# The edge sort of a graph layer: a running count replaced by comparisons within a row, and sort chunks interleaved with node tiles

### What is the reference?

```python
xn = _layernorm(x)
gathered = edge_val[:, None] * xn[edge_col]          # 50000 edges; edge_row = src, edge_col = dst
support = segment_sum(gathered, edge_row, 3125)
gnn = relu(concatenate([xn, support], axis=1) @ W + b)
x = x + gnn + mix(xn)
x = x + ffn(_layernorm(x))
```

### What was edited?

- The fold of the flags into half as many columns goes; TensorE counts from the 20 columns of every chunk of `member`, which now lie with the column outside and the chunk inside.
- The running count goes, and with it ScalarE's cast of the flags. Its place is taken by 19 comparisons of the edges' tiles within a chunk (`same`), summed by 19 matmuls, and by 25 matmuls over the flags times the base of their group (`prod`, now one float16 array made in five steps).
- These sums are made ahead of the node tiles. Six node tiles (`AHEAD`) then run ahead of chunk 0, and after each of the chunks 0 to 18 comes one of the other 19.
- VectorE splits the places of the first two chunks off first (`slots(0, 2)`), and does the other 18 after chunk 0's one-hot matrices and the scatter's offsets.
- GpSimd no longer adds the bias to `ACC` in 25 steps; VectorE does so at once after the scatters. The last scatter of each chunk takes `KL` = 80 rows instead of 128. The loads of the mixing weights stand between the stores of `y`.
- The one-hot matrices and the chunk's matmuls are as they were.

```diff
-BIAS = (12, 18)
+AHEAD = 6
+KL = KG - (GCOL - 1) * 128 + 2
@@ TensorE
-            pe.wait_ge(e_half, 1)
-            for c in range(KC // 2):
-                mm = nc.tensor.matmul(ps[0:T, 0, 0:NT * NK], ident_b[0:T, 0:T], fold1[:, :, c], start=(c == 0), stop=(c == KC // 2 - 1))
+            pe.wait_ge(e_mem, 1)
+            for c in range(KC):
+                mm = nc.tensor.matmul(ps[0:T, 0, 0:NT * NK], ident_b[0:T, 0:T], member[:, :, c, :], start=(c == 0), stop=(c == KC - 1))
             mm.then_inc(e_cnt, 1)
+            pe.wait_ge(e_pairs, 1)
+            for d in range(1, KC):
+                lo = NK * d if d > 1 else 0
+                nc.tensor.matmul(ps[0:T, 3, lo:EC], ident_b[0:T, 0:T], same[:, d - 1, lo:EC], start=(d == 1), stop=False)
...
+            for u in range(5):
+                pe.wait_ge(e_prod, u + 1)
+                for t in range(5 * u, 5 * u + 5):
+                    mm = nc.tensor.matmul(ps[0:T, 3, 0:EC], ident_h[0:T, 0:T], prod[:, t, :, :].rearrange("p c k -> p (c k)"),
+                                          start=False, stop=(t == NT - 1))
+            mm.then_inc(e_slot, 1)
...
-            turn(0)
-            for t in range(NT):
+            def tile(t):
                 if t + 1 < NT:
                     turn(t + 1)
                 nodes(t)
-                if t in (17, 18, 20, 21, 22):
-                    sum_slots((17, 18, 20, 21, 22).index(t))
-
+
+            turn(0)
+            for t in range(AHEAD):
+                tile(t)
             for k in range(NK):
                 pe.wait_ge(e_hot, k + 1)
...
                 mm.then_inc(e_mm, 1)
+                if AHEAD + k < NT:
+                    tile(AHEAD + k)
@@ ScalarE
-            act.wait_ge(e_mem, 1)
-            nc.scalar.activation(rank, member, ACT.Copy).then_inc(e_cast, 1)
...
             for k in range(NK):
                 stage_out(k)
+                if AHEAD + k < NT:
+                    tile(AHEAD + k)
@@ GpSimd
-            for t in range(BIAS[0]):
-                add_bias(t)
...
             for k in range(NK):
                 pool.wait_ge(e_stage, k + 1)
                 for g in range(GCOL):
-                    pool.indirect_dma_start(io["rec_d"], bass.IndirectOffsetOnAxis(didx[:, GCOL * k + g:GCOL * k + g + 1], 0),
-                                            stage[:, k, g, :], None).then_inc(e_scat, 16)
+                    m = 128 if g + 1 < GCOL else KL
+                    pool.indirect_dma_start(io["rec_d"], bass.IndirectOffsetOnAxis(didx[0:m, GCOL * k + g:GCOL * k + g + 1], 0),
+                                            stage[0:m, k, g, :], None).then_inc(e_scat, 16)
@@ VectorE
+            for d in range(1, KC):
+                pair_ = V.tensor_tensor(same[:, d - 1, NK * d:EC], tile_c[:, NK * d:EC], tile_c[:, 0:EC - NK * d], ALU.is_equal)
+            pair_.then_inc(e_pairs, 1)
...
+            for u in range(5):
+                V.tensor_tensor(prod[:, 5 * u:5 * u + 5, :, :], member[:, 5 * u:5 * u + 5, :, :],
+                                ebase.rearrange(tk, t=NT)[:, 5 * u:5 * u + 5, :].unsqueeze(2).to_broadcast([T, 5, KC, NK]),
+                                ALU.mult).then_inc(e_prod, 1)
...
-            V.tensor_tensor_scan(rank_f, rank_f, member_f, 0.0, ALU.add, ALU.max).then_inc(dve_step, 1)
...
+            slots(0, 2)
             for k in range(NK):
...
                 if k == 0:
                     v.wait_ge(e_offs, 1)
-                    V.tensor_reduce(dest, gcmp, AX, ALU.add).then_inc(e_first, 1)
+                    chain(V.tensor_reduce(dest, gcmp, AX, ALU.add))
+                    chain(V.tensor_tensor(dest, dest, keep, ALU.mult))
+                    V.tensor_tensor(didx.rearrange("p (k g) -> p k g", k=NK), dest, spare, ALU.add).then_inc(e_dest, 1)
+                    slots(2, NK)
+                if k == 2:
+                    block_tiles()
+
+            v.wait_ge(e_scat, 16 * NK * GCOL)
+            V.tensor_tensor(ACC, ACC, bg[0:T, :].unsqueeze(1).to_broadcast([T, NT, C]), ALU.add).then_inc(acc_init, 1)
```

More of the change, by code:

```diff
@@ L171, in build @@
         mean_, var_ = [cut(NT)[0:T, :] for _ in range(2)]
-        rank = A[0:T, 0:NT * EC].rearrange("p (t c) -> p t c", t=NT)
-        member = A[0:T, NT * EC:NT * EC + NT * EC // 2].bitcast(BF16).rearrange("p (t c) -> p t c", t=NT)
+        prod = A[0:T, 0:NT * EC // 2].bitcast(F16).rearrange("p (t c k) -> p t c k", t=NT, c=KC)
+        cut = cutter(A[:, NT * EC // 2:])
+        same = cut((KC - 1) * EC // 2, BF16)[0:T, :].rearrange("p (s n) -> p s n", s=KC - 1)
+        tile_c = cut(EC // 2, BF16)[0:T, :]
+        pc = cut(EC)[0:T, :]
+        e_q = cut(EC // 2, BF16)[0:T, :]
+        member = A[0:T, NT * EC:NT * EC + NT * EC // 2].bitcast(BF16).rearrange("p (t c k) -> p t c k", t=NT, c=KC)
         cut = cutter(A)
@@ L181, in build @@
         w_e, src_f, tile_f, e1 = [cut(EC)[0:T, :] for _ in range(4)]
-        fold1 = S[0:T, 0:NT * NK * KC // 4].bitcast(BF16).rearrange("p (n c) -> p n c", c=KC // 2)
         zero = S[:, 3750:3750 + SPARE // BQ * GE * NF // 2]
-        cut = cutter(A[:, 15000:])
-        prod = [cut(1000, F16)[0:T, :].rearrange("p (t c) -> p t c", c=EC) for _ in range(2)]
         cut = cutter(A[:, 15000:])
@@ L194, in build @@
         staged = cut(NK * GCOL * GE * NF // 2)
-        ebase, enext = staged[0:T, 0:NT * NK], staged[0:T, NT * NK:2 * NT * NK]
+        ebase = staged[0:T, 0:NT * NK // 2].bitcast(F16)
         stage = staged.bitcast(BF16).rearrange("p (k g n) -> p k g n", k=NK, g=GCOL)
@@ L210, in build @@
         cut = cutter(R)
-        tile_b = cut(EC // 2, BF16)[0:T, :]
         bits_a, bits_b = [cut(EC, I32)[0:T, :] for _ in range(2)]
@@ L223, in build @@
         pa, pb = [cut(EC)[0:T, :] for _ in range(2)]
-        e_q = cut(EC // 2, BF16)[0:T, :]
         e_p = bn[0:T, 40:40 + EC // 2].bitcast(BF16)
@@ L228, in build @@
         ng, gcum, gcum2, gfirst, koff, delta = [cut(NT * NK) for _ in range(6)]
-        pc = gcum[0:T, 0:EC]
         tot_b = cut(NT * NK // 2, BF16)[0:T, :]
         lval = cut(GCOL)
-        dest, over_, spare = [cut(NK * GCOL).rearrange("p (k g) -> p k g", k=NK) for _ in range(3)]
+        dest, over_, spare, keep = [cut(NK * GCOL).rearrange("p (k g) -> p k g", k=NK) for _ in range(4)]
         ktot = cut(NK)
@@ L311, in build @@
         ft_ready, f2_ready = sem("ft_ready"), sem("f2_ready")
-        e_tile, e_mem, e_cast, e_field = sem("edge_tiles"), sem("edge_members"), sem("edge_members_cast"), sem("edge_fields")
-        e_bits, e_offs, e_first = sem("edge_bits"), sem("edge_offsets"), sem("edge_first_rows")
-        e_half, e_cnt, e_totb, e_pre = sem("edge_folded"), sem("edge_counts"), sem("edge_counts_copied"), sem("edge_prefixes")
+        e_tile, e_mem, e_pairs, e_field = sem("edge_tiles"), sem("edge_members"), sem("edge_pairs"), sem("edge_fields")
+        e_bits, e_offs = sem("edge_bits"), sem("edge_offsets")
+        e_cnt, e_totb, e_pre = sem("edge_counts"), sem("edge_counts_copied"), sem("edge_prefixes")
         e_groups, e_small = sem("edge_groups"), sem("edge_tile_totals")
@@ L370, in _ @@
                 sp.dma_start(y_t[:, t, :], ybuf[t % YB]).then_inc(y_out[t % YB], 16)
[L372 to L380, removed]
+                if t == AHEAD + 4:
+                    sp.wait_ge(etile_ready, 1)
+                    sp.dma_start(tile_row[0:1, :], etile_i).then_inc(tile_row_in, 16)
+                    sp.wait_ge(e_dest, 1)
+                    sp.dma_start(wq, io["w_qT"].rearrange("(k p) c -> p k c", p=128)).then_inc(ld_w, 16)
+                    sp.dma_start(dw, io["w_dw"]).then_inc(ld_w, 16)
+                    sp.dma_start(gamma, io["bn_gamma"]).then_inc(ld_w, 16)
+                    sp.dma_start(beta, io["bn_beta"]).then_inc(ld_w, 16)
+                    sp.dma_start(wres, io["w_resT"].rearrange("(k p) c -> p k c", p=128)).then_inc(ld_w, 16)
+                    sp.dma_start(bres, io["b_res"].partition_broadcast(T)).then_inc(ld_w, 16)
+            sp.wait_ge(e_scat, 16 * NK * GCOL)
+            sp.dma_start(recs_raw.rearrange("p q e f -> p q (e f)"),
+                         io["rec_d"][0:SPARE, :].rearrange("(q p g) n -> p q (g n)", q=4, p=BQ)).then_inc(recs_in, 16)
             sp.wait_ge(bd_zeroed, 1)
@@ L384, in _ @@
                              io["w_pwT"].rearrange("k (j a c) -> k j a c", j=OC, a=4)[:, :, a, :]).then_inc(ld_bd, 16)
-            sp.wait_ge(e_scat, 16 * NK * GCOL)
-            sp.dma_start(recs_raw.rearrange("p q e f -> p q (e f)"),
-                         io["rec_d"][0:SPARE, :].rearrange("(q p g) n -> p q (g n)", q=4, p=BQ)).then_inc(recs_in, 16)
             sp.dma_start(b2f, io["b2"]).then_inc(b_in, 16)
@@ L462, in _ @@
             pool.wait_ge(pool_c, 7)
+            l3 = lval.unsqueeze(1).to_broadcast([128, NK, GCOL])
+            for g in range(GCOL):
+                P.tensor_scalar(gcmp[:, :, g, :], gfirst_k, lval[:, g:g + 1], None, ALU.is_le)
```

(146 more changed lines are left out.)

### What does the profiler show before the change?

How to read it: one execution, slowest core, us unless ns; L and a number is a source line. 1 busy time by engine, 2 the same in 40 slices (tenths; PEclk the granted TensorE clock), 3 DMA queues, 4 the chain that set the end, 5 groups by cost and what they waited for, 6 DMA issues and landing times.

```text
span 1329.7 us, 20049 instructions
## 1 busy us (share of the span) xinstructions
PE 1098.3 (83%) x5473; PEld 834.2 (63%) x5474; DVE 745.1 (56%) x1504; ACT 615.1 (46%) x1551; POOL 745.7 (56%) x683
## 2 busy tenths in 40 slices
PE   3889994999578777788777758459999999999996
PEld 0345552555366566566555426449999999999995
DVE  8977661666467877777877567562223223223220
ACT  3651111555876767766865451423333333333331
POOL 3787886777777777777777760113333333333331
PEclk9995555999788889988997755569999999999998
DMA  6111001333333333333333388842222222222221
GB/s 157 43 54 50 8 8 36 106 106 105 105 103 102 104 102 101 104 104 100 103 103 101 101 132 250 300 129 33 33 40 33 32 40 32 32 40 32 32 40 17
DMA packets 65708, 108.13 MB, mean 81 GB/s; under 512 B 16397, under 2 KB 47346, under 8 KB 65634
## 3 DMA queue, kind: packets, MB, share of 16 engines
q0 software_dynamic: 33792, 73.36, 23.8%
q1 hardware_dynamic: 28182, 30.14, 7.4%
q10 hardware_dynamic: 3660, 3.80, 0.9%
HBM read 88.77 MB, written 18.47 MB: 81 GB/s over the span
## 4 chain that ended last, share of the span: by engine, by line
PE 66%; DVE 12%; issue 9%; DMA 7%; POOL 2%; ACT 2%; DVEq 2%; ACTq 0%; POOLq 0%
PE ps L734 15%; PE ps L745 15%; PE ps L606 10%; PE ps L585 7%; DMA arena_c<-y_d,arena_e 5%; PE ps L615 5%; PE ps L653 4%; DVE arena_c L1184 4%; PE ps L563 3%; POOL arena_c L510 2%; PE ps L684 1%; PE ps L638 1%; PE ps L724 1%; PE ps L691 1%; ACT arena_e L825 1%
## 5 line engine op out<-in xcount | busy, mean ns | idle before, releaser
L510 POOL DMA_INDIRECT arena_c<-y_d,arena_e x440 | 431.2, 980 | 140.3 <-issue 85.6
L606 PE MATMUL ps<-arena_c,arena_e 128*125 128x256 f32 x880 | 288.1, 448 | 123.9 <-DVE arena_c L1184 62.2
L606 PEld LDWEIGHTS ps<-arena_c,arena_e 128*125 128x125 f32 x880 | 168.4, 213 | 225.0 <-issue 111.5
L1184 DVE TENSOR_TENSOR arena_c<-arena_c,ps 125x256 f32 x440 | 183.1, 416 | 124.8 <-PE ps L606 109.6
L825 ACT ACTIVATE arena_e<-arena_e 128x125 f32<-128x125 bf16 x440 | 202.5, 509 | 97.3 <-PE ps L606 74.9
L534 POOL DMA_INDIRECT out<-arena_a,bn x56 | 88.8, 1586 | 279.3 <-ACT arena_a L968 276.2
L745 PE MATMUL ps<-arena_c,arena_d 128*128 x896 | 208.4, 386 | 0.0
L957 ACT ACTIVATE arena_d<-ps,small 128x128 f32<-128x128 f32 x448 | 121.6, 382 | 180.5 <-PE ps L734 180.5
L745 PEld LDWEIGHTS ps<-arena_c,arena_d 128*128 128x128 f32 x896 | 165.6, 190 | 27.0
L1440 DVE TENSOR_SCALAR arena_a<-ps,small 128x128 f32<-128x128 f32 x112 | 40.8, 405 | 210.5 <-PE ps L724 210.5
L585 PE MATMUL ps<-arena_a 125*128 125x144 bf16 x400 | 104.3, 440 | 7.4 <-DVE arena_a L1128 7.4
(11 more groups left out here) (316 smaller groups left out, 1388.4 us busy)
## 6 DMA issues: line engine op xcount, KB each, us to landing
arena_c<-in_W SPq DMA_DIRECT2D x8, 1024.0 KB, 16.3
arena_a<-in_W SPq DMA_DIRECT2D x8, 1024.0 KB, 12.9
arena_c<-y_d,arena_e POOLq DMA_INDIRECT x440, 2.8
x<-in_x SPq DMA_DIRECT2D x5, 560.0 KB
out<-x ACTq DMA_DIRECT2D x5, 560.0 KB
z_d<-x SPq DMA_DIRECT2D x5, 560.0 KB
y_d<-arena_c SPq DMA_DIRECT2D x15, 125.0 KB
y_d<-arena_a SPq DMA_DIRECT2D x10, 125.0 KB
```

Of the source, the lines that this page charges most:

```text
L510: pool.indirect_dma_start(ring[:, b % GR, :], None, io["y_d"], bass.IndirectOffsetOnAxis(gix[:, b:b + 1], 0)).then_inc(gth[b % GR], 16)
L606: nc.tensor.matmul(pair(b), sel[b % SR], ring[:, b % GR, :], start=True, stop=True).then_inc(g_mm, 1)
L1184: V.tensor_tensor(part, part, pair(b), ALU.add).then_inc(g_acc, 1)
```

### How long did it take before?

| | before |
|---|---|
| median of 3 runs | 1330.96 us (1329.27 to 1331.02) |
| the profiled execution | 1331.53 us, span 1329.7 us |
| TensorE, TensorE weight load, VectorE busy | 83%, 63%, 56% |
| ScalarE, GpSimd busy | 46%, 56% |
| chain that ended last | PE 66%, DVE 12%, issue 9%, DMA 7% |

### What did the forecast say?

The prediction took TensorE to bound the kernel's front (node tiles, then the sort); its terms, -11 - 10 + 11 + 7 + 25, gave +22 us, lowered to +17 for overlapped waits: 1348 us, range 1285 to 1368.

### Faster or slower?

Run time went up by 1.1%.

| | before | after |
|---|---|---|
| median | 1330.99 us (10 runs) | 1346.15 us (9 runs) |
| ratio of after to before | | 1.0111, 95% interval 1.0096 to 1.0127 |
| profiled execution, span | 1329.7 us | 1345.4 us |

The changed kernel is slower by 15.2 us, and the forecast was 1348 us. One of its nine runs took 2531.05 us and is left out of the ratio; the other eight took 1341.62 to 1348.70 us.

The account below looks back on a forecast made before the run.

Parts of the forecast that it names:

- node tiles start later: Ahead of the node tiles: five products and small work now precede the normalisation, delaying the tiles' start by about 11 us.
- gap ahead of the sort goes: Between node tiles and sort: removing the running count takes only TensorE's gap of about 11 us from the path.
- wait ahead of chunk 1: At the start of the sort: TensorE idles an estimated 7 us more while VectorE's preparation of chunk 1 is held up.
- 19 tiles between chunks: Within the sort: nineteen node tiles at a mostly low clock cost 1 to 1.5 us more each, about 25 us.
- backlog of the scatters: Behind the sort's last matmul: GpSimd's remaining scatters shrink from 14.6 us to some 4.5 us, 10 us less.
- A strided read, not the clock, limits the chunks: Sort's matmuls on TensorE: reading strided columns at 1.83 ns each sets the pace, so chunks stay at 5.2 us.
- The clock stays mostly low: TensorE during the sort: chunks keep the clock mostly low, so node tiles between them cost 1 to 1.5 us more each.
- five products ahead of the normalisation: Ahead of the node tiles: products of 2000 elements, 1.2 us each, which with small work delay the tiles about 11 us.
- VectorE waits for the scatter's offsets: Before chunk 1: VectorE cannot prepare its matrices until the offsets are there, estimated at 7 us more of idle TensorE.
- The reason given: Scatters behind the sort: backlog shrinks once a chunk comes less often than GpSimd's 4 to 5 us for three scatters.
- The alternative: Sort: strided read follows the clock, dense tiles keep it full, chunk 2.6 us, kernel about 1288 us; faster given 0.31.

### Why was the prediction right, and where its terms missed?

**Main cause.** The sort's chunks of 20 matmuls read both operands with a stride of 20 bfloat16 elements, and take as long at the half clock of 1.2 GHz (5.22 us) as at the full one of 2.4 GHz (5.21 us). So neither the higher clock that the alternation brings nor the removal of the running count can shorten the sort, which TensorE bounds before and after. What the change does is to put 19 float32 node tiles, which do follow the clock (1.72 us at full, 3.4 at half), from a stretch at full clock between chunks where the clock keeps falling, and to start all node tiles 16.1 us later. The late start is paid back by what goes elsewhere (11.6 us ahead of the sort and 6.0 us behind it, in the table below), and the 17.4 us more for the tiles remain. With all 25 tiles put back ahead of the sort the kernel took 1329.27 us, against 1346.15 with the change and 1330.08 before. With the normalisation put ahead of the slot products instead (and nine tiles ahead) it took 1335.27 us, so the start was worth time too.

**The sum, from the two traces.** From the first transposition of a node tile to the end of the last chunk, and then to the first projection of the gather loop:

| term | forecast | measured |
|---|---|---|
| node tiles start later | +11 | +16.1 (39.2 to 55.3 us) |
| gap ahead of the sort goes | -11 | -7.4 idle, -4.2 slot sums moved ahead |
| wait ahead of chunk 1 | +7 | 0 |
| 19 tiles between chunks | +25 | +17.4 (2.85 us each instead of 1.93) |
| backlog of the scatters | -10 | -6.0 |
| sum | +22, given as +17 | +15.9; the first projection starts at 244.5 us instead of 228.5 |

The gap forecast at 11 us was 7.4 us of idle TensorE; the chain of waits does not show the two node tiles that ran in the rest of it. The time of the profiled execution moved by 15.7 us: all that came before the gather loop was passed on, and next to nothing was added behind it.

- *A strided read, not the clock, limits the chunks.* Right. It was taken from one figure, 1.83 ns a column for 144 and for 500 strided columns alike, both at the pace of the half clock (the clock's row shows 1.00 there, but it also shows 1.00 for the first node tile, which took 3.78 us; at 0.50 after the change it took 3.64 us). What a chunk does at the full clock it could not tell; that part was a guess that came true. The trace after has it at full clock, 5.21 us, and with the matrices laid out without a stride a chunk took 1.42 us at full clock and 2.6 at half. The Trainium skill, "SBUF — State Buffer", section "Door 1: The DMA port swizzle", says that SBUF has 16-byte lines and that an access which goes on to another line pays for it; by that rule a step of 40 bytes pays at each element. The traces agree: 1.8 ns a column with the stride at either clock, against 0.5 ns at the full clock and 0.9 ns at half without it.
- *The clock stays mostly low, so that a node tile between chunks costs 1 to 1.5 us more.* The step that missed most. The granted clock was 0.74 to 0.91 in stretches of 20 us through the sort, and a tile cost 0.92 us more.
- *Node tiles start 11 us later, for five products ahead of the normalisation and small work.* Mis-sized: 16.1 us. The five products took 6.0 us, as estimated. But the last 14 small steps of the normalisation took 6.6 us (47.88 to 54.53) where they had taken 2.9; three of them took 4.0 us together and ended within 0.05 us of the end of an operation of GpSimd's on the group offsets, and with the steps moved ahead of that work they took 2.9 us again.
- *VectorE waits for the scatter's offsets, and TensorE idles 7 us ahead of chunk 1.* Wrong: TensorE did not idle. GpSimd had them at 58.9 us, and the matrices of chunk 1 were ready at 72.3 us, before chunk 0 had ended. GpSimd's subtraction of 500 numbers in each partition for the offsets had taken 21.8 us beside the running count and ended 1.0 us after it; the same one takes 1.3 us without it. The removed operation had held up GpSimd too.
- *Scatters run on for 14.6 us behind the last matmul, and for 4.5 us after the change.* The first figure was misread: it was counted from the end of the chain's row of 380 matmuls (201.1 us), which covers 19 of the 20 chunks. The last of the 20 chunks ended at 206.3 us, so the backlog was 10.4 us, and it is 4.4 now. The reason given, that chunks come less often than three scatters take, does not hold either: in the changed kernel with all node tiles ahead of the sort a chunk comes every 5.2 us, as before, and the scatters still end 4.4 us behind. Before the change GpSimd added the bias to node tiles from 109.0 to 117.7 us and began its first scatter at 118.6 us, 11 us after chunk 0's matmuls.

The misses (+5, -1, -7, -8, +4) partly cancel, to -6, and the 17 us given were already 5 us under the sum; so that the time came out 2 us from the forecast is luck in part; the direction and its cause are not. The alternative, that the strided read follows the clock (1288 us), is refuted by the chunk's 5.21 us at full clock.

### What carries over to other kernels?

Before work is interleaved to keep TensorE's clock up, see whether the matmul that dominates follows the clock at all: compare its pace with that of the same columns read without a stride, as one that is bound by its operand's layout gains nothing from it while its dense neighbours pay for the lower clock. A layout that is right for TensorE can move the cost: with the one-hot matrices laid out without a stride VectorE's rate was nearly halved and GpSimd's scatters took 2.4 to 3.5 us, and the kernel took 1337.83 us, still more than before. Interleaving pays where another engine sets the pace of the loop (33 us in that layout, against all node tiles ahead), and costs where TensorE does (17 us in this one).

### What did the runs show of the hardware that was not expected?

- Strided bfloat16 operands (step 40 bytes): 0.26 us for a matmul of 144 columns at clock 1.00 and 0.50. Without a stride: 0.07 us at 1.00 and 0.13 at 0.50. The layout of both operands was changed at once; the counting matmuls of before, which read a plain identity matrix and 500 columns with a step of 20 bytes, took 0.91 us each, the same 1.83 ns a column.
- While VectorE compares or multiplies two SBUF operands for 2.8 to 3.2 us, a GpSimd scatter that has begun ends only 0.8 us after that operation (36 of 39); with VectorE idle it takes 0.96 us. The Trainium skill, "SBUF — State Buffer", section "Who interferes with whom", infers that such a two-operand operation does not hold up the making of descriptors; the scatters measured here say otherwise. The same section has an operation with two SBUF inputs contend with a GpSimd instruction that reads SBUF, and a scatter reads its offsets there. Which resource they share was not isolated.
- A small VectorE operation (125x25 float32) took 1.97 us instead of 0.18 beside a GpSimd subtraction of 128x500 elements that took 2.04 us, and ended with it.
